# Projections of four batches at a time instead of two, with 512 columns in each K and Q matmul

## What was changed

The projections work on four batches (a quad) at a time, so there are 8 rounds and not 16. A K or Q group is still 24 matmuls with 128x128 weights, but each now has 512 columns (four batches). V comes first in a round: its two groups have 48 matmuls of 256 columns each (two batches). The low part of the context is written over the loaded context. K and Q results share one ring of two slots, and each group's results are stored by themselves, in pieces of 512 bytes rather than 1 KB. After the first quad, x has two tiles for four batches: the third and fourth batch of a quad are loaded when the low parts of the first two are made, and normalized and split while V and K are projected. The sums of the feed-forward weights are made in four rounds of a quarter each. The first quad's order of loads and splits is rewritten. The last quad's eight Q groups are run in the first step of attention. The core of the diff:

```diff
--- before
+++ after
-BLOCKS_FROM = 11
+QUAD = 4
+QUADS = BATCHES // QUAD
+
+BLOCKS_FROM = 3
 GROUP_MM = KC * TERMS
 
 
-PAIR_GROUPS = 12
-FIRST_Q = 4
+QUAD_GROUPS = 12
+FIRST_K, FIRST_Q = 2, 4
+
+RING_USES = 5
...
-        self.cT_raw = home("cT_raw", [P, KC, 2, P], F32, 8 * KB)
         self.lb_raw = home("lb_raw", [P, EMBED], F32, 28 * KB)
-        self.cT, self.xT = ([home(f"{n}_{t}", [P, KC, 2, P], F32R, (at + 8 * i) * KB) for i, t in enumerate(("hi", "lo"))]
-                            for n, at in (("cT", 0), ("xT", 16)))
+        self.cT, self.xT = ([home(f"{n}_{t}", [P, KC, QUAD, P], F32R, at[i] * KB) for i, t in enumerate(("hi", "lo"))]
+                            for n, at in (("cT", (0, 172)), ("xT", (16, 44))))
+        self.cT_raw = home("cT_raw", [P, KC, QUAD, P], F32, 172 * KB)
...
+        self.x_nat = [home(f"x_nat{i}", [P, EMBED], F32, at * KB) for i, at in enumerate((164, 168, 188, 192))]
+        self.raw_x = [home(f"raw_x{i}", [P, EMBED], F32, at * KB) for i, at in enumerate((32, 36, 156, 160))]
...
-        self.q_ring = [[home(f"q_ring{i}_{t}", [P, 2, 2, P], F32R, (188 + 4 * i + 2 * j) * KB)
-                        for j, t in enumerate(("hi", "lo"))] for i in range(2)]
-        self.moments = [home(f"moments{i}", [P, P, 2], F32, (196 + i) * KB) for i in range(2)]
-        self.v_out = home("v_out", [P, 2, KVD], F32, 198 * KB)
+        self.ring = [[home(f"ring{i}_{t}", [P, QUAD, P], F32R, (188 + 4 * i + 2 * j) * KB)
+                      for j, t in enumerate(("hi", "lo"))] for i in range(2)]
+        self.v_out = home("v_out", [P, QUAD, KVD], F32, 196 * KB)
...
+def x_tile(tiles, i, b):
+
+    return tiles[b if i.at(0) else b % 2]
+
+
+def x_loads(i, b):
+    return 1 if i.at(0) else i.n * 2 + b // 2
...
+        need(sp, g.projected, i.n * QUAD_GROUPS - QUAD_GROUPS + FIRST_Q)
         sp.dma_start(m.cT_raw[:, :, b, :], src.rearrange("p (k t) -> p k t", k=KC)).then_inc(g.c_loaded[b], DMA)
...
+        src = args["x_t"][i.n * QUAD + b]
+        if not i.at(0):
+            need(sp, g.x_lo, i.n * QUAD + b - 1)
+        sp.dma_start(x_tile(m.raw_x, i, b)[:, :], src).then_inc(x_tile(g.xt_loaded, i, b), DMA)
...
+    def store_chunk(i, group):
+
+        if not i.within(QUADS):
+            return
+        quad, c = (k_quads, group - FIRST_K) if group < FIRST_Q else (q_quads, group - FIRST_Q)
+        dst = [quad[i.n][:, t, :, c * P:(c + 1) * P].rearrange("b p q -> p b q") for t in range(2)]
+        need(sp, g.drained, i.n * QUAD_GROUPS + group + 1)
+        slot = ring_slot(group)[0]
...
+            sp.dma_start(dst[t], m.ring[slot][t][:, :, :].bitcast(F32)).then_inc(g.ring_stored[slot], DMA)
...
+    def load_blocks(r):
+
+        for n, (k, h) in enumerate(((1, 1), (0, 1), (0, 0), (1, 0))):
+            for o in WF_SUMS:
+                if SUM_HOME[o] == (k, h):
+                    need(sp, g.wf_sum_stored[WF_SUMS.index(o)], r * DMA)
+            sp.dma_start(m.w_block[k, h][:, :],
+                         wf_v[:, 4 * k + r, h * HALF:(h + 1) * HALF]).then_inc(g.block_loaded[n], DMA)
+
+    def store_sums(r):
+        for n, o in enumerate(WF_SUMS):
+            sp.wait_ge(g.wf_sum, 4 * r + n + 1)
+            sp.dma_start(m.w_sums[o][:, r, :], m.w_block[SUM_HOME[o]][:, :]).then_inc(g.wf_sum_stored[n], DMA)
...
-            store_q(i + (-1), 3)
-            load_xt(i + 1, 0)
-            load_x_nat(i + 2, 0)
-            load_x_nat(i + 2, 1)
-        elif s == 1:
-            load_xt(i + 1, 1)
-        elif s == 3:
-            store_k(i)
-        elif s == 4:
+            for group in (QUAD_GROUPS - 2, QUAD_GROUPS - 1):
+                store_chunk(i + (-1), group)
+            if not i.at(0):
+                for b in (2, 3):
+                    load_xt(i, b)
             for b in range(2):
+                load_x_nat(i + 1, b)
+            for b in (2, 3):
+                spread_moments(i, b)
+        elif s == 2:
+            store_v(i)
+        elif s >= 4:
+            store_chunk(i, s - 2)
+        if s == 4:
+            for b in range(QUAD):
                 load_c(i + 1, b)
-        elif s == 5:
-            store_v(i)
-        elif s in (6, 8, 10):
-            store_q(i, s // 2 - 3)
-            if s == 10:
-                for b in range(2):
-                    store_moments(i + 2, b)
-                for b in range(2):
-                    spread_moments(i + 2, b)
-        if i.const() and (i.n, s) in BLOCK_LOADS:
-            load_block(BLOCK_LOADS[i.n, s])
-        if i.const() and (i.n, s) in SUMS_STORED:
-            store_sum(SUMS_STORED[i.n, s])
-        if i.at(PAIRS - 2) and s == 11:
+            for b in range(2):
+                load_xt(i + 1, b)
+        elif s in (6, 7):
+            load_x_nat(i + 1, s - 4)
+        if s == 7:
+            for b in range(2):
+                store_moments(i + 1, b)
+        elif s == 8:
+            for b in range(2):
+                spread_moments(i + 1, b)
+        elif s == 11:
+            for b in (2, 3):
+                store_moments(i + 1, b)
+        if i.const() and BLOCKS_FROM <= i.n < BLOCKS_FROM + 4:
+            if s == BLOCKS_LOADED:
+                load_blocks(i.n - BLOCKS_FROM)
+            if s == SUMS_STORED:
...
             if r == 0:
-                need(pe, g.drained, i.n * PAIR_GROUPS + group - 3)
-                need(pe, g.x_lo if group >= FIRST_Q else g.c_lo, i.n * 2 + 2)
+                need(pe, g.drained, i.n * QUAD_GROUPS + group - 3)
+                if group >= FIRST_Q:
+                    need(pe, g.x_lo, i.n * QUAD + QUAD)
             if i.at(0) and r % (2 * TERMS) == 0:
-                w = k // 2 + (0 if group < 2 else 4 if group < FIRST_Q else 8 if group < FIRST_Q + 4 else 12)
+                w = k // 2 + (0 if group < FIRST_K else 4 if group < FIRST_Q else 8 if group < FIRST_Q + 4 else 12)
                 pe.wait_ge(*by_turns(g.w_lo, w))
-            if group < 2:
-                out = bank[:, 0:2 * P]
-                weights = m.wkv[term % 2][:, k, group * P:(group + 1) * P]
+            if group < FIRST_K:
+                b = 2 * group + part
+                if mm_of_group == 0:
+                    if i.at(0):
+                        pe.wait_ge((g.c_lo_first, g.c_lo)[b % 2], b // 2 + 1)
+                    else:
+                        need(pe, g.c_lo, i.n * QUAD + b - 1)
+                out = bank[:, part * KVD:(part + 1) * KVD]
+                weights = m.cT[term // 2][:, k, b, :]
+                data = m.wkv[term % 2][:, k, KVD:]
+            elif group < FIRST_Q:
+                out, c = bank[:, :], group - FIRST_K
+                weights = m.wkv[term % 2][:, k, c * P:(c + 1) * P]
                 data = m.cT[term // 2][:, k].rearrange("p b t -> p (b t)")
-            elif group < FIRST_Q:
-                out = bank[:, 0:KVD]
-                weights = m.cT[term // 2][:, k, group - 2, :]
-                data = m.wkv[term % 2][:, k, KVD:]
             else:
-                out = bank[:, 0:2 * P]
+                out = bank[:, :]
                 h, c = divmod(group - FIRST_Q, 4)
                 weights = m.wq[h][term % 2][:, k, c * P:(c + 1) * P]
                 data = m.xT[term // 2][:, k].rearrange("p b t -> p (b t)")
-            mm = nc.tensor.matmul(out, weights, data, start=(r == 0), stop=(r == GROUP_MM - 1))
-        if first + n == GROUP_MM:
+            mm = nc.tensor.matmul(out, weights, data, start=(mm_of_group == 0), stop=(mm_of_group == GROUP_MM - 1))
...
+        if first + n == (2 * GROUP_MM if group < FIRST_K else GROUP_MM):
             mm.then_inc(g.projected, 1)
...
+        need(act, g.xn_ready, i.n * QUAD + b + 1)
+        need(act, g.projected, i.n * QUAD_GROUPS)
...
+            drain_high(i + (-1), QUAD_GROUPS - 1)
+        else:
             drain_high(i, s - 1)
-        if s == 6:
-            context_high(i + 1, 0)
-        if s == 7:
-            context_high(i + 1, 1)
+        if s in (0, 2) and not i.at(0):
+            x_high(i, s)
+            x_high(i, s + 1)
+        if i.at(0) and s in (4, 5):
+            for w in (2 * s + 4, 2 * s + 5):
+                split_w(w)
+        if 6 <= s < 6 + QUAD:
+            context_high(i + 1, s - 6)
...
-            drain_low(i + (-1), PAIR_GROUPS - 1)
-        if s in (0, 1) and not i.at(0):
-            x_low(i, s)
-        if s in (9, 10):
-            before_variance(i + 2, s - 9)
+            drain_low(i + (-1), QUAD_GROUPS - 1)
+            if not i.at(0):
+                x_low(i, 0)
+                x_low(i, 1)
+        if s in (5, 6, 9, 10):
+            before_variance(i + 1, (5, 6, 9, 10).index(s))
         if s > (2 if i.at(0) else 0):
             drain_low(i, s - 1)
-        if i.at(0) and s in (3, 4):
-            split_w(6 + 2 * s)
-        if s in (4, 6):
-            centre(i + 1, s // 2 - 2)
-        if s in (5, 7):
-            scale(i + 1, s // 2 - 2)
-        if s == 8:
-            row_stats(i + 2, 0)
-        if s == 9:
-            variance(i + 2, 0)
```

(270 more changed lines are left out.)

231 lines of the change are left out of this document (91 added, 140 removed).

## The program it belongs to

```python
# Wq 1024x1024; Wk, Wv 1024x256; Wo 1024x1024; 32 query heads, 8 key/value heads of 32
q   = layernorm(x) @ Wq + bq
k   = ctx @ Wk + bk
v   = ctx @ Wv + bv
w   = softmax(q k^T / sqrt(32))            # by head; 4 query heads share a key head
x1  = x + tanh(g0) * ((w v) @ Wo + bo)
n2  = layernorm(x1)
out = x1 + tanh(g1) * (n2 @ weight^T + bias + lora(n2))
```

## The kernel as it stood

| | |
|---|---|
| median of 3 runs | 1678.71 us |
| time of the profiled execution | 1678.57 us |
| its span in the trace | 1676.7 us |
| PE busy | 1627.2 us (97%), 10948 matmuls |
| VectorE (DVE) busy | 1040.6 us (62%) |
| ScalarE (ACT) busy | 780.3 us (47%) |
| GpSimd (POOL) busy | 769.9 us (46%) |
| PE matmuls in the chain that ended last | line 670 (projections) 31%, line 729 21%, lines 694 and 808 7% each |
| load of one batch of x, transposed (512 KB) | 6.9 us, median from issue to landing |
| granted TensorE clock over the span | 0.993 of full speed |

### One profiled run, no edit

The page is one execution under the profiler, slowest core; times in us unless marked ns, Lnnn a source line. Parts: engine busy times, 40 slices in busy tenths (PEclk is TensorE's granted clock), DMA queues, the critical chain, the costliest instruction groups (busy, mean ns, idle before and its releaser), DMA issues.

```text
span 1676.7 us, 34237 instructions
## 1 busy us (share of the span) xinstructions
PE 1627.2 (97%) x10948; PEld 1396.5 (83%) x10948; DVE 1040.6 (62%) x1976; ACT 780.3 (47%) x2729; POOL 769.9 (46%) x604
## 2 busy tenths in 40 slices
PE   6899999999999999999999999999988999999998
PEld 5899999999999977777777777777766778778777
DVE  7654444444564466666666666666667676766764
ACT  4222222222222577777777777777763223333332
POOL 4231112211122265555555555555557666576675
PEclk9999999999999999999999999999989999999999
DMA  7765566556875965555555555565652122222221
GB/s 267 236 190 163 182 195 199 163 163 197 278 252 195 289 156 151 150 150 150 150 153 156 154 155 154 154 155 155 172 174 99 59 100 79 72 100 75 75 100 50
DMA packets 158799, 262.76 MB, mean 157 GB/s; under 512 B 18369, under 2 KB 106305, under 8 KB 158242
## 3 DMA queue, kind: packets, MB, share of 16 engines
q1 hardware_dynamic: 158754, 262.17, 52.7%
HBM read 178.20 MB, written 83.92 MB: 156 GB/s over the span
## 4 chain that ended last, share of the span: by engine, by line
PE 77%; DVE 8%; POOL 7%; issue 5%; DMA 2%; ACT 1%; POOLq 0%; DVEq 0%; SPq 0%; ACTq 0%
PE bank L670 31%; PE bank L729 21%; PE bank L694 7%; PE bank L808 7%; PE bank L683 6%; PE bank L710 4%; POOL x L1570 3%; POOL a_full L1556 3%; DVE a_op_lo L1345 2%; DVE stats L1312 1%; PE bank L765 1%; DMA queries<-q_ring_lo 1%; DVE parts L1354 1%; PE bank L824 1%; POOL w_op_lo L1477 0%
## 5 line engine op out<-in xcount | busy, mean ns | idle before, releaser
L932 ACT ACTIVATE probs<-bank,neg_max 128x128 f32<-128x128 f32 x1024 | 362.0, 366 | 185.3 <-DVE neg_max L1229 185.3
L1505 POOL TENSOR_TENSOR probs<-probs,inv_sum 128x512 f32<-128x512 f32 x256 | 266.2, 1040 | 342.2 <-DVE inv_sum L1235 342.2
L670 PE MATMUL bank<-xT_hi,wq_hi 128*128 128x256 f32 x1024 | 293.0, 286 | 8.5 <-DVE q_ring_lo L1118 4.8
L670 PE MATMUL bank<-xT_hi,wq_lo 128*128 128x256 f32 x1024 | 291.5, 285 | 0.0
L670 PE MATMUL bank<-xT_lo,wq_hi 128*128 128x256 f32 x1024 | 291.3, 284 | 0.0
L1483 POOL TENSOR_TENSOR cT_lo<-cT_raw,cT_hi 128x1024 fp32r<-128x1024 f32 x31 | 91.6, 2970 | 340.0 <-ACT cT_hi L884 340.0
L1226 DVE TENSOR_REDUCE row_max<-bank 128x4 f32<-128x512 f32 x256 | 175.6, 686 | 95.3 <-PE bank L683 95.3
L909 ACT ACTIVATE q_ring_hi<-bank,bq_col 128x256 fp32r<-128x256 f32 x128 | 60.6, 474 | 327.3 <-PE bank L670 318.5
L932 ACT ACTIVATION_READ_ACCUMULATOR probs<-bank,neg_max 128x1 f32 x1024 | 207.9, 203 | 0.0
L670 PEld LDWEIGHTS bank<-xT_hi,wq_hi 128*128 128x128 f32 x1024 | 198.3, 194 | 9.2 <-DVE q_ring_lo L1118 5.0
L1570 POOL TENSOR_TENSOR x<-x,parts 128x512 f32<-128x512 f32 x128 | 176.3, 1398 | 58.5 <-ACT parts L1015 52.3
(11 more groups left out here) (121 smaller groups left out, 3556.9 us busy)
## 6 DMA issues: line engine op xcount, KB each, us to landing
q_stack<-queries SPq DMA_DIRECT2D x96, 512.0 KB, 6.8
cT_raw<-in_ctx SPq DMA_DIRECT2D x32, 512.0 KB, 6.9
x_nat<-in_x SPq DMA_DIRECT2D x32, 512.0 KB, 6.6
raw_x<-in_x_t SPq DMA_DIRECT2D x32, 512.0 KB, 6.9
queries<-q_ring_hi SPq DMA_DIRECT2D x64, 256.0 KB, 2.6
queries<-q_ring_lo SPq DMA_DIRECT2D x64, 256.0 KB, 3.2
raw_x<-in_x SPq DMA_DIRECT2D x32, 512.0 KB, 8.6
attended<-x_out SPq DMA_DIRECT2D x32, 512.0 KB, 8.0
```

Of the source, the lines that this page charges most:

```text
L670: mm = nc.tensor.matmul(out, weights, data, start=(r == 0), stop=(r == GROUP_MM - 1))
L932: ins = nc.scalar.activation(m.probs[s % 4][:, j, :], m.score_ps[s % 2][:, j * P:(j + 1) * P], ACT.Exp, bias=m.neg_max[:, s, j:j + 1], sca ...
L1505: nc.gpsimd.tensor_tensor(m.probs[s % 4][:, :, :], m.probs[s % 4][:, :, :], m.inv_sum[:, s, :].unsqueeze(2).broadcast_to([P, GROUPS, P]), ...
```

## Timing with the edit

New time over old: 0.9893, so faster.

The kernel after takes 1661.17 us (median of 4 runs, 1659.80 to 1662.13) beside 1679.24 us for the kernel before in the same comparison. The ratio is 0.9893, with a 95% interval of 0.9876 to 0.991. The profiled execution has a span of 1659.1 us, 17.6 us less than before, and 9032 matmuls, 1916 fewer in the records.

A forecast was written before the change was run, and what follows sets the result against it. The prediction took TensorE to bound the projection stage once started. From 1678.7 us it took 20 for matmuls, added 1 for the start and 2 for quad boundaries, and took 1 for the attention entry: about 1661 us, range 1650 to 1675.

The forecast's parts named there:

- The saving of a matmul: Projection stage: each 512-column K or Q matmul saves about 10 ns over two of 256; 1920 save 20 us.
- The start: Kernel start: Q begins near 50 us, a loss of 28 to 31 us, about 1 us worse than before.
- The boundary between rounds: Quad boundary: V and K nearly cover late x work; 0 to 1 us lost in each of seven rounds, 2 us in all.
- The strongest rival: Projections: 512-byte stores and bunched loads delay late x, Q waits 4 us a round; ends near 1690 us; slower 0.10.
- The entry to attention: Entry to attention: more filler per step may gain 1 us.

## Afterwards

### Why the prediction was right, and which of its terms were not

The forecast was 1661 us, and 1661.17 us were measured, 18.1 us less than before. The main cause is the one that was named: TensorE bounds the projections (it is never idle there), and 1920 matmuls of 512 columns cost it less than 3840 of 256. A round of four batches takes 65.94 us where two rounds of two took 69.12 us, eight times 3.18 or 25.4 us. With the rounds of four batches kept and only their K and Q matmuls cut back to 256 columns, a round took 69.1 us again and the kernel 1684.2 us. That is slower than before the change, so nothing else in the new rounds made the gain. But that the sum came out to the microsecond is luck: its errors cancel.

- **The saving of a matmul, put at 20 us in all, was 25.4.** The forecast took 229 ns for 512 columns from the feed-forward stage and 239 for two of 256, 10 ns apart (9.7 before rounding, which would be 18.7 us). In the projections 512 columns take 226.8 ns ((65.94 - 11.52) / 240, 11.52 being the unchanged V) and two of 256 take 240.0 (2 x 34.56 / 288). The difference, 3.18 us over 240 matmuls, is 13.3 ns. The mechanism was right. The size was a difference of two nearly equal numbers, from two stages, and 3 ns of error in it are a quarter of the gain.
- **The start, put at 1 us worse, was 0.7 worse.** Q was expected near 50 us and began at 49.7 us. The time without work went from 29.4 to 30.2 us.
- **The boundary between rounds, put at 2 us in all, cost nothing.** The late two batches of x were ready 20.0 us after the round's begin, within the 20 to 22 that were counted, and TensorE had V and K to do for 22.1 us. The strongest rival, stores in pieces of 512 bytes that hold back the late half of x, did not come: the DMA share in the rounds rose from 0.61 to 0.71, but VectorE's waits for a DMA between 100 and 500 us were 2.2 us in all. ScalarE did wait for stores there, 49.6 us in six waits, and TensorE waited for nothing.
- **The entry to attention, put at 1 us better, was 6.9 us worse.** This is the step that failed. The forecast looked at the filler there (Q matmuls of the last four batches, run between the score matmuls of the first batch), took more of it for a gain, and did not look at what else had changed its place: with four batches the low part of x fills the space in which the output bias row and the first two x tiles of the residual had been loaded ahead of need. Their loads now wait for the last projection and then queue behind the six loads of the third batch's K and Q. TensorE stood idle for 5.3 us behind the bias row. With the load of that row alone moved ahead, the idle was still 3.5 us, with the x tiles as its cause, and the kernel took 1659.5 us. With all three loads moved ahead, that wait was gone, the entry was 6.2 us shorter, and the kernel took 1654.1 us.

So 5.4 us more of saving and 2 us less at the boundaries were set against 8 us more at the entry. With the three loads moved ahead, the change is worth 23.7 us (1677.75 to 1654.08 in one comparison) and not 18.1.

### What to carry to other kernels

A matmul stream that keeps TensorE full has a price by the column and a price by the matmul; read both from two widths in the same stage before estimating what wider matmuls give. When a tile grows, list every tile that shares its space and ask when each of those may now be loaded: the loss sits where they are first used, here in the next stage. After moving one load, look at the next one in the same queue before calling the wait gone, since one that ends later than the first stays hidden behind it.

### What the runs showed of the hardware

**The price of a matmul.** A matmul of 256 columns starts every 120.0 ns and one of 512 every 226.75 ns, at a granted clock of 1.00 (2.4 GHz). So a column costs 106.75 / 256 = 0.417 ns, and a matmul 120.0 - 106.75 = 13.25 ns beside its columns. The Trainium skill, page "TensorE: Matmul & The Clock Gate", section "Back-to-back issue gap", gives 2.5 ns beside 1/2.4 ns a column for an isolated gap; by that the change would have been worth an estimated 1920 x 2.5 = 5 us. The column agrees with the traces here, the fixed part doesn't, and 25.4 us were measured. Every matmul here has a weight load of its own and operands of type fp32r; no run parts the two.

At the lower clock the fixed part does not show. Behind a wait at the start, both kernels run Q matmuls at a granted clock of 0.50, which is 1.2 GHz (PE from 50 to 54 us, before and then after):

```profile
50.00:54.00 4.00, 4.00 (x20) 0.50 1.08 374
```

```profile
50.00:54.00 4.00, 4.00 (x10) 0.50 0.63 168
```

There 256 columns start every 213 ns (49.97 to 54.88 us, 23 steps) and 512 every 427 ns (50.27 to 54.11 us, nine steps), so two narrow matmuls took as long there as a wide one. What the change gains, it gains at full clock.

**What a wait cost beside its idle time.** TensorE in the kernel after, in steps of 5 us around its wait (busy us and matmuls, granted clock, DMA share, GB/s):

```profile
575.00:580.00 5.00, 4.85 (x30) 1.00 1.03 215
580.00:585.00 5.00, 1.50 (x9) 0.90 1.04 346
585.00:590.00 5.00, 3.19 (x12) 0.50 0.26 65
590.00:595.00 5.00, 5.00 (x30) 0.92 0.00 2
595.00:600.00 5.00, 5.00 (x32) 1.00 0.95 224
```

After the wait of 5.3 us the clock is at 0.50, its lower level of 1.2 GHz, and it is back at full speed from 595 us on. From the first to the fourth sum of values TensorE is busy for 39.38 us with 221 matmuls, at a mean granted clock of 0.93; with the three loads moved ahead it is busy for 37.83 us with 220, at 1.00. So the wait cost about 1.5 us beside its idle time.

**VectorE beside GpSimd.** At the start, the last two low parts of the first quad's x took far longer than later ones, while GpSimd split weights (VectorE, then GpSimd, in the kernel after):

```profile
42.96 6.65 DVE L1136 TENSOR_TENSOR xT_lo<-raw_x,xT_hi 128x1024 fp32r<-128x1024 f32 x2
```

```profile
42.83 2.42 POOL L1519 TENSOR_TENSOR wq_lo<-wq_raw,wq_hi 128x1024 fp32r<-128x1024 f32 x1 [4.62 <-ACT wq_hi L908]
45.87 2.66 POOL L1519 TENSOR_TENSOR wq_lo<-wq_raw,wq_hi 128x1024 fp32r<-128x1024 f32 x1 [0.62 <-ACT wq_hi L908]
```

They took 6.65 us against 2.44 us at the second quad, and TensorE's first Q group waited for the second of them. The Trainium skill, page "SBUF — State Buffer", section "SBUF: two separate sides", says that a VectorE instruction with two inputs from SBUF and a GpSimd instruction that reads SBUF share a pair of ports, which the one that starts first holds for its whole length. The trace agrees: each of the two took about 2.1 us more (a mean of 3.3 against 1.2 us) beside GpSimd instructions of 2.4 and 2.7 us, and the second ended at 49.61 us, 1.1 us after GpSimd's second, about one undisturbed instruction of 1.2 us. No run took GpSimd's splits away from there, so it is not shown that the total would gain the 4.2 us.
